# A seven-point convolution layer: queries, late weights and a gather moved, a product's columns reordered, scaled additions made plain

**Trace summary.** One profiled execution on the slowest core, in us unless ns is written; L12 is line 12 of the kernel. 1 busy time (PEld: TensorE's weight loads), 2 busy tenths in 40 slices (PEclk: granted clock), 3 DMA queues, 4 the chain that ended last, 5 costly groups with the idle time before them and its releaser, 6 DMA issues. The chain is left out here.

```text
span 522.7 us, 7089 instructions; the slowest of 8 cores (510.9 to 522.7 us)
## 1 busy us (share of the span) xinstructions
PE 443.3 (85%) x2645; PEld 329.3 (63%) x2645; DVE 289.4 (55%) x592; ACT 189.3 (36%) x365; POOL 60.1 (11%) x44
## 2 busy tenths in 40 slices
PE   2739991799879996789989899899998998889983
PEld 1338670666658774444677576667668996758551
DVE  4567858884885454346322420844305330997697
ACT  4265440516250221123631110613311221697395
POOL 7500120400000000003340000040000000120021
PEclk9969997799969997899968869989998999999998
DMA  8800000061326156405892052003376752000002
GB/s 248 279 1 1 1 1 0 1 186 54 115 63 177 52 131 166 125 7 153 240 345 89 0 126 60 1 0 157 145 207 128 159 111 82 0 2 1 2 13 80
DMA packets 33289, 48.47 MB, mean 93 GB/s; under 512 B 5512, under 2 KB 29032, under 8 KB 32424
## 3 DMA queue, kind: packets, MB, share of 16 engines
q1 hardware_dynamic: 32232, 46.78, 31.7%
q10 hardware_dynamic: 1024, 1.25, 0.8%
HBM read 30.03 MB, written 17.99 MB: 92 GB/s over the span
## 5 line engine op out<-in xcount | busy, mean ns | idle before, releaser
L162 PE MATMUL psum<-small_consts 128*128 128x320 f32 x186 | 62.3, 483 | 12.0 <-DMA small_consts<-small_in 9.6
L526 PE MATMUL psum<-stream_high,wconv_high 128*98 128x392 f32 (+1 forms) x184 | 65.2, 354 | 8.3 <-DVE stream_low L756 8.3
L526 PE MATMUL psum<-stream_low,wconv_high 128*98 128x392 f32 (+1 forms) x184 | 64.3, 349 | 0.0
L526 PE MATMUL psum<-stream_high,wconv_low 128*98 128x392 f32 (+1 forms) x184 | 64.2, 349 | 0.0
L162 PEld LDWEIGHTS psum<-small_consts 128*128 128x128 f32 x186 | 37.4, 211 | 29.3 <-issue 9.6
L567 PE MATMUL psum<-band,vt 112*32 112x336 f32 (+6 forms) x312 | 40.2, 642 | 11.4 <-DMA band<-image 7.9
L526 PEld LDWEIGHTS psum<-stream_high,wconv_high 128*98 128x98 f32 x184 | 31.7, 172 | 16.1 <-DVE stream_low L756 8.5
L567 PEld LDWEIGHTS psum<-band,vt 112*32 112x32 f32 x312 | 23.2, 136 | 27.8 <-issue 23.5
L526 PEld LDWEIGHTS psum<-stream_low,wconv_high 128*98 128x98 f32 x184 | 31.7, 172 | 5.2
L526 PEld LDWEIGHTS psum<-stream_high,wconv_low 128*98 128x98 f32 x184 | 31.6, 171 | 5.4
L1873 POOL CAST hq<-act 128x448 fp8e5<-128x448 f16 x14 | 10.1, 722 | 155.8 <-DVE act L2077 125.2
(11 more groups left out here) (287 smaller groups left out, 836.4 us busy)
## 6 DMA issues: line engine op xcount, KB each, us to landing
band<-image SPq DMA_DIRECT2D x30, 224.0 KB, 3.7
image<-prob SPq DMA_DIRECT2D x12, 392.0 KB, 4.3
turn<-rowf SPq DMA_DIRECT2D x6, 768.0 KB, 3.4
colin<-turn SPq DMA_DIRECT2D x12, 336.0 KB
m<-m_in SPq DMA_DIRECT2D x1, 3584.0 KB, 18.8
band<-image SPq DMA_DIRECT2D x12, 176.0 KB, 3.5
ma<-ma_in SPq DMA_DIRECT2D x1, 1624.0 KB, 22.1
band<-taps_in SPq DMA_DIRECT2D x1, 1372.0 KB, 11.9
```

The source lines that it names most:

```text
L162: nc.tensor.matmul(out[:, 0:WARM_COLS], s.k["ident"][:, :], s.small_consts[:, 0:WARM_COLS], start=True, stop=True)
L526: last = nc.tensor.matmul(ps(key)[0:2 * TAPS, 0:2 * pairs * QV], wconv[w][:, first:first + 2 * TAPS], rows if pairs == QC else rows[:, q0: ...
```

**Timings so far.**

| | us |
|---|---|
| median of 3 runs | 525.58 (524.38 to 526.79) |
| profiled execution | 524.72 |
| its span on the slowest core | 522.7 (cores: 510.9 to 522.7) |
| PE busy | 443.3 (85%) |
| DVE busy | 289.4 (55%) |
| ACT busy | 189.3 (36%) |
| POOL busy | 60.1 (11%) |

**Task.**

```python
def _L0_conv_ref(x, w_qkv, b_qkv, w_dm, b_dm, bias_table, w_proj, b_proj):
    NUM_HEADS, WIN, PAD = 3, 7, 3
    ...
    qkv = jnp.einsum('oc,bchw->bohw', w_qkv, x) + b_qkv[None, :, None, None]
    qkv = qkv.reshape(B, 3, nh, hd, H, W)
    q, k, v = (qkv[:, 0], qkv[:, 1], qkv[:, 2])
    qk = jnp.concatenate([(q * scale).reshape(B * nh, hd, H, W), k.reshape(B * nh, hd, H, W)], axis=1)
    attn = jax.lax.conv_general_dilated(qk, w_dm, (1, 1), padding=[(PAD, PAD), (PAD, PAD)], ...) + b_dm
    attn = attn.reshape(B, nh, WIN * WIN, H, W) + bias_table.T.reshape(1, nh, WIN * WIN, 1, 1)
    attn = jax.nn.softmax(attn, axis=2)
    v_pad = jnp.pad(v, ((0, 0), (0, 0), (0, 0), (PAD, PAD), (PAD, PAD)))
    vw = jnp.stack([v_pad[..., i // WIN:i // WIN + H, i % WIN:i % WIN + W] for i in range(WIN * WIN)], axis=3)
    out = jnp.sum(vw * attn[:, :, None], axis=3).reshape(B, C, H, W)
    return jnp.einsum('oc,bchw->bohw', w_proj, out) + b_proj[None, :, None, None]
```

**Modification.**

- In the common order, the queries of the next head stand ahead of the product at point one (before: ahead of that at two), the late weights behind the first product of the second head with its turn and normalise (before: behind the fifth product of the first head), and the second gather of a head behind the product at one rather than at 1/2.
- For the first head, chunks 1 and 3 of the queries are copied by DVE, 0 and 2 by ACT; ACT rounds the taps of the first point in its stream step. The pool starts its sums of taps when DVE's half-point sums are done.
- A product's columns are ordered (half of the image, row pair, column) where they were (row pair, half, column).
- The factor -1/2 of point zero is put into its taps. Additions into the logits are plain; at minus two the terms are multiplied in place by 2, 4 and 4 ahead of the additions for the phases 1, 2 and 3.

```diff
@@ -262,7 +262,8 @@
 SLOT = W // 4 + 2
 
 
-SCALE = {HALF_POINT: 32 / 45, ONE: -1 / 3, MINUS_ONE: 1 / 9, TWO: 1 / 36, MINUS_TWO: -1 / 60, ZERO: -1 / 2}
+SCALE = {HALF_POINT: 32 / 45, ONE: -1 / 3, MINUS_ONE: 1 / 9, TWO: 1 / 36, MINUS_TWO: -1 / 60}
+TAP_SCALE = {ZERO: -1 / 2}
 
 
 RUNS = [(h, p, 0, QC) for h in range(NH) for p in range(POINTS)][:WHOLE - POINTS]
@@ -288,14 +289,15 @@
     order = [("queries", 0), ("streams", 0), ("values", 0)] + [("streams", n) for n in range(1, AHEAD)]
     for r, (h, p, q0, n) in enumerate(RUNS):
         step = (r - FULL_RUNS) // (POINTS - WHOLE) if r >= FULL_RUNS else None
-        if p == AHEAD - 1 and h < last:
+        if p == ONE and h < last:
             order += [("queries", h + 1)]
         order += [("convolve", r)]
         if r == 0:
             order += [("values", 1)]
         if h and p == 0:
             order += [("turn", h - 1, i) for i in range(STEPS)] + [("normalise", h - 1, i) for i in range(STEPS)]
-            order += [("gather", h - 2, 1)] if h >= 2 else []
+        if h >= 2 and p == ONE:
+            order += [("gather", h - 2, 1)]
         if 0 < h < last and p == ZERO:
             order += [("gather", h - 1, 0)]
         if step == 0 and p == FIRST_GATHER:
@@ -306,7 +308,7 @@
             order += [("gather", last - 1, 1)]
         if r + AHEAD < NH * POINTS:
             order += [("streams", r + AHEAD)]
-        if r == AHEAD:
+        if r == POINTS:
             order += [("late_weights", 0)]
     order += [("turn", last, 1), ("normalise", last, 1)]
     for step in range(STEPS):
@@ -413,6 +415,7 @@
                     last = nc.gpsimd.memset(stream[n][:, :, 0:NT:NT - 1, :].bitcast(F32), 0.0)
                 last.then_inc(cleared, 1)
                 pool.wait_ge(raw_loaded, 16)
+                pool.wait_ge(taps_summed, 1)
                 nc.gpsimd.tensor_tensor(e1, tap[0], tap[2], ALU.add)
                 nc.gpsimd.tensor_tensor(o1, tap[1], tap[3], ALU.add)
                 nc.gpsimd.tensor_tensor(e1b, tap[4], tap[6], ALU.add).then_inc(ones_summed, 1)
@@ -522,10 +525,10 @@
                              for w, q in ((0, 0), (0, 1), (1, 0))]
                     for i, (k, j, w, q) in enumerate(steps):
                         first = ((FIRST_TAP[p] + k) * NJ + j) * 2 * TAPS
-                        rows = stream[q][:, p, j:j + NPR, k:k + QV].rearrange("p (a q) v -> p q a v", a=2)
+                        rows = stream[q][:, p, j:j + NPR, k:k + QV].rearrange("p (a q) v -> p a q v", a=2)
                         last = nc.tensor.matmul(ps(key)[0:2 * TAPS, 0:2 * pairs * QV],
                                                 wconv[w][:, first:first + 2 * TAPS],
-                                                rows if pairs == QC else rows[:, q0:q0 + pairs, :, :],
+                                                rows if pairs == QC else rows[:, :, q0:q0 + pairs, :],
                                                 start=(i == 0), stop=(i == len(steps) - 1))
                     last.then_inc(filled(key), 1)
 
@@ -620,7 +623,7 @@
                 return prob[:, :, step, 1:LIVE + 1].rearrange("p d (y e) -> p d y e", e=DY)[:, :, :, 0:WIN]
 
             def as_logits(tile, r):
-                return tile[0:2 * TAPS, 0:2 * RUNS[r][3] * QV].rearrange("t (q a v) -> t q a v", a=2, v=QV)
+                return tile[0:2 * TAPS, 0:2 * RUNS[r][3] * QV].rearrange("t (a q v) -> t q a v", a=2, v=QV)
 
             def summed_at(p):
 
@@ -645,10 +648,6 @@
                 def copy(out, in_):
                     return nc.scalar.activation(out, in_, ACT.Copy)
 
-                act.wait_ge(taps_summed, 1)
-                for k in range(SEGMENTS[HALF_POINT]):
-                    last = copy(short(0, HALF_POINT, k), at_point[HALF_POINT][k])
-                last.then_inc(taps_rounded, 1)
                 act.wait_ge(cleared, 1)
 
                 def values_out(part):
@@ -658,7 +657,7 @@
                             "p (i c) -> p i c", c=C)).then_inc(emptied(("v", k)), 1)
 
                 def qk_out(h):
-                    for c in range(4):
+                    for c in range(4) if h else (0, 2):
                         full(act, ("qk", h, c))
                         if h and c == 0:
 
@@ -678,17 +677,19 @@
 
                 def short_taps(p):
 
-                    if p in (ONE, MINUS_ONE):
+                    if p == HALF_POINT:
+                        act.wait_ge(taps_summed, 1)
+                    elif p in (ONE, MINUS_ONE):
                         act.wait_ge(ones_summed, p + 1)
                     elif p in (TWO, MINUS_TWO):
                         act.wait_ge(taps_summed, p - 1)
                     for k in range(SEGMENTS[p]):
-                        last = copy(short(0, p, k), at_point[p][k])
+                        last = nc.scalar.activation(short(0, p, k), at_point[p][k], ACT.Copy, scale=TAP_SCALE.get(p, 1.0))
                     last.then_inc(taps_rounded, 1)
 
                 def streams(n):
                     h, p = divmod(n, POINTS)
-                    if h == 0 and p:
+                    if h == 0:
                         short_taps(p)
                     act.wait_ge(stream_summed, n + 1)
                     if h:
@@ -754,6 +755,14 @@
 
                 def minus(out, a, b):
                     return nc.vector.tensor_tensor(out, a, b, ALU.subtract)
+
+                def queries_out():
+
+                    for c in (1, 3):
+                        full(dve, ("qk", 0, c))
+                        for src, dst in placed(0, c):
+                            last = nc.vector.tensor_copy(dst, src)
+                        last.then_inc(emptied(("qk", 0, c)), 1)
 
                 def half_sums():
                     link(combine(half_a, tap[3], 0.5, tap[2]))
@@ -815,7 +824,9 @@
                     if h == 0:
                         dve.wait_ge(taps_rounded, p + 1)
                         for k in range(SEGMENTS[p]):
-                            last = minus(short(1, p, k), at_point[p][k], short(0, p, k))
+                            last = nc.vector.scalar_tensor_tensor(
+                                out=short(1, p, k), in0=at_point[p][k], scalar=TAP_SCALE.get(p, 1.0),
+                                in1=short(0, p, k), op0=ALU.mult, op1=ALU.subtract)
                         last.then_inc(taps_ready, 1)
                         if p == ONE:
                             two_sums()
@@ -840,17 +851,18 @@
                         link(combine(total, src, SCALE[p], difference))
                         combine(difference, src, -SCALE[p], difference).then_inc(emptied(key), 1)
                         moved(dve, key)
-                        total, difference = as_logits(pair[1], r), as_logits(pair[0], r)
-                        for o in range(4):
-                            src = difference if o % 2 else total
-                            out, factor = phase(r, o), 2.0 ** o if p == MINUS_TWO else 1.0
-                            last = combine(out, src, factor, out)
+                        for o in (0, 1, 2, 3):
+                            terms = pair[0 if o % 2 else 1][:, at]
+                            if p == MINUS_TWO and o:
+                                link(nc.vector.tensor_scalar_mul(terms, terms, (None, 2.0, 4.0, 4.0)[o]))
+                            out = phase(r, o)
+                            last = nc.vector.tensor_tensor(out, out, as_logits(pair[0 if o % 2 else 1], r), ALU.add)
                         last.then_inc(combined, 1)
                         dve.wait_ge(combined, pairs_before(r) + 1)
                     elif p in (ZERO, INFINITY):
                         full(dve, key)
                         out = phase(r, 0 if p == ZERO else 3)
-                        combine(out, as_logits(ps(key), r), SCALE.get(p, 1.0), out).then_inc(emptied(key), 1)
+                        nc.vector.tensor_tensor(out, out, as_logits(ps(key), r), ALU.add).then_inc(emptied(key), 1)
 
                 def shift(h, step):
                     if h:
@@ -884,7 +896,9 @@
                 half_sums()
                 dve.wait_ge(cleared, 1)
                 for stage, h, *at in layer0_order():
-                    if stage == "streams":
+                    if stage == "queries" and h == 0:
+                        queries_out()
+                    elif stage == "streams":
                         streams(h)
                     elif stage == "convolve":
                         phases_out(h)
```

**Outcome.** Faster: a run takes 2.6% less time than it did.

The changed kernel takes 512.63 us (median of 4 runs, 508.97 to 513.43) against 525.22 us (524.38 to 526.79). That is 12.6 us, or 2.4%, faster by the medians. The ratio of all runs is 0.9743 (2.6%), with a 95% interval of 0.9689 to 0.9797. The forecast was 511 us.

A forecast was written before the change was run, and what follows sets the result against it. PE was taken to be held up by DVE's late start and by the gap ahead of the first transposes, its own work then setting them; 19 minus about 5 gives 14 to 15 us, so 511 us, range 503 to 521.

The forecast's parts named there:

- Its mechanism for the start: First layer's start: queries split between ACT and DVE, half-point sums free of the pool's additions; first stream 5 to 6 us earlier.
- Its largest step: Ahead of the first transposes: query wait and late weights leave that stretch; transposes at about 75 instead of 94.3, some 19 us.
- PE's own work then sets the turn, at about 75 us: First head: PE's 46.2 us of work, moved to a start near 28.5, decides when the first transposes come.
- 6.5 us of waiting for queries: Ahead of the first transposes: DVE's 6.47 us wait for the second head's queries leaves, as they are taken two products earlier.
- The part given back in the second head: Next head: DVE gains 8.1 us of late weights, loses a 6.39 us query wait, plus table loads and multiplications; about 5 us.
- two table loads of ACT: Second head: square roots now stand between exponentials and bring two table loads of 1.28 us.
- the work is only shifted: Experiments' theory A: DVE is one unbroken chain to the second head's transposes; only its start counts, moving work within is neutral.
- the gap of PE is won: Experiments' theory B: PE's idle time ahead of the first transposes, 14.1 us before, is what the change wins back.
- The forecast's first gather: First gather: the band's second half is cleared later, so it may wait some 2 us.
- plain additions as no gain: Logit additions: plain ones gain nothing over fused ones; the 902 ns of the logit form was given no change.
- the three multiplications as about 1 us per head: DVE, point minus two: three extra multiplications, about 1 us per head.
- the way to 529 us: Reordered columns slow logit accesses or products' reads: 12 us on DVE's path, late weights colliding in head two; slower given 0.06.

The follow-up runs named there:

- the start alone: Kernel before with query chunks 1 and 3 copied by DVE, first taps rounded in the stream step, pool's additions behind DVE's half-point sums: 519.81 us, ratio 0.9932.

**Why the prediction was right.**

**The main cause.** The time fell by 12.6 us because DVE, which feeds PE in the first layer, waits less for ACT, and because one wait of PE itself was filled. By kernels that carried parts of the change alone, the new start brings the end of the first layer forward by about 4 us (230.0 to 226.0 us on the same cores), the new order by 8.3 us (230.1 to 221.8), both by 12.7. The reordered columns and plain additions, with the added multiplications, take back 1.1, and 11.6 us are left.

The forecast was 14 to 15 us. Its mechanism for the start was right, its size a little off. Its largest step, 19 us won up to the first transposes of finished logits, missed: 11.4 us came. That the time still landed 1.6 us from the forecast is in part luck, since 5.4 us between the second and the third head's transposes had no term in it.

**The start was mis-sized by a little.** The forecast was a first stream (a sum of input columns, made by DVE) at about 25 us where it had been 30.70, and 5 to 6 us won. The slowest core began it at 23.31 us, but the first product won only 4.4 us on the mean of cores (33.9 to 29.5). The pool's additions had been moved out of DVE's half-point sums (0.57 us each, where several had taken 1.26). Now they run beside the stream's three sums, which take 1.05 to 1.41 us instead of 0.61, and beside the first rounding error of the taps (1.38 us instead of 0.56): 2.8 us given back. The pool's own additions take up to 1.38 us there and 1.02 alone. The Trainium skill, page "SBUF — State Buffer", section "SBUF: two separate sides", says that a VectorE operation with two SBUF inputs and a GpSimd operation that reads SBUF block each other on a shared port pair; the trace agrees, since DVE's same form is back at 0.60 us once the pool is done. With the start alone changed, the lead of 4.7 us was still 4.8 us at the last head's transposes.

**"PE's own work then sets the turn, at about 75 us" was the step that failed.** The first transposes came at 82.8 us on the mean of cores: behind the start, the stretch ahead of them shrank by 7.0 us and not by the 14 that follow from the forecast. Both parts of the step were off.

First, DVE still sets them, and PE waits 4.3 to 5.1 us for it. Taking 6.5 us of waiting for queries out of DVE's chain was counted as gain, but moving the queries forward puts ACT's 7 us of copies ahead of the tap rounding that DVE needs next: a wait of 5.9 us stands there instead. With only the queries moved back the first transposes came at 82.4 us, about the same. What moved them, behind the start, was the late weights (the constants of the later layers, 8.1 us of DVE's work) alone: put back, they made that 90.8 us, the 8 us of their own length.

Second, PE's own work ended later too. The forecast took it over from before as 46.2 us, to about 75. In the changed kernel PE stands 3.6 to 4.7 us (mean 4.1) ahead of the last moved query products, until ACT has copied logits out of PSUM. The clock granted behind that wait was 0.50, the 1.2 GHz level, from 45 to 50 us on the slowest core, where the kernel before had 1.00 in that stretch. PE is through with its products at 78.3 us on the mean. With only the queries moved back it has no such wait and is through at 73.1 us. So even with no wait for DVE the first transposes could not have come before 78 us.

**The part given back in the second head had the right size, but not for all of the stated reasons.** About 5 us was forecast; the distance from the first head's transposes to the second's grew from 47.7 to 52.8 us, 5.1 us. The forecast's terms were 8.1 us of late weights, less the 6.4 us wait for queries, with 2.6 us for two table loads of ACT and 1 us for multiplications. The table load among the late weights did not reach DVE: they took 8.1 us with it (98.3 to 106.4 us on one core) and 8.1 without. The second load stands behind the second head's transposes. On the other side the wait for ACT did not go whole, 1.7 us of it stayed. The two misses, 2.6 and 1.7 us, nearly cancel, so the agreement is in part luck.

The late weights' 8.1 us cost so little there because of the moved queries, and the other way round: DVE's work and ACT's 7 us of query copies now run at the same time. With the late weights put back, DVE waited 6.11 us for ACT at that place instead of 1.70, the first layer ended 4.9 us later and the ratio to the kernel before was 0.9921 (full change: 0.9743). With the queries put back, a DVE wait of 6.78 us returned, the layer ended 5.5 us later and the ratio was 0.9920. Each of these kernels still has one of the two moves, and both reach the second head's transposes at 139.0 and 139.2 us, no earlier than the start alone (137.2) with the 1.8 us that the columns, additions and multiplications cost up to there; with both moves it is 135.6. Either alone is worth nothing there, together 3.4 to 3.6 us. Neither "the work is only shifted" nor "the gap of PE is won" describes that.

**Left out: the gather.** The forecast gave no term to the moved gather (PE's sum of the values, its second half for the first head). But the kernel before had PE stand 3.5 to 4 us ahead of it, until ACT had added the next head's first product and freed a PSUM bank. Behind one more product that wait is gone. Putting it back cost 3.3 us between the second and the third head's transposes (35.4 to 38.7), 3.0 at the end of the layer. The forecast's first gather, on the other hand, was to wait some 2 us for its band; it waits 6.7 us on the slowest core. That is mostly hidden, since on most cores PE still had to wait for DVE, by up to 1.5 us, ahead of the second head's transposes. The stretch between the second and the third head's transposes shrank by 5.4 us in all (40.8 to 35.4). Part of the rest is the third head's queries: with the queries put back it took 37.2 us.

**Additions and columns.** The forecast took plain additions as no gain and the three multiplications as about 1 us per head. Both hold: a plain addition takes 931 ns, a fused one 930 in the kernel that has start and order changed and nothing else, and three multiplications of 394 ns are 1.2 us. With additions, columns and multiplications left as before, the stretch from the first product to the second head's transposes was 1.8 us shorter (104.3 against 106.1). The feared slowing of products by the new columns, named as the way to 529 us, came out reversed: a product became about 10% shorter. That brought little, since PE waits for DVE in the first two heads (its wait ahead of the first transposes grew from 0.8 to 4.3 us or more); between the second and the third head's transposes, ahead of which PE does not wait for DVE, 0.9 us was left of it.

**What to carry to other kernels.**

An operation moved forward in a common order leaves one queue position and takes another on every engine that has a share in it: before a vanished wait is counted as gain, look at what now stands behind the moved operation on that engine and who needs it next. Pair long work of one engine with long work of another; here 8 us of constants on DVE and 7 us of copies on ACT hid each other. Before an idle gap of the busiest engine is called its own, add up the chain of the engine that ended it.

**What the runs showed of the hardware.**

At the full granted clock a matmul's rate depended on how its moving operand was traversed. The same 392 elements of each partition, the same weights and output size, read as 14 x 2 x 14 with the half in the middle or as 28 rows of 14 in order: 49 against 54 starts in 10 us, which is 0.204 against 0.185 us each. Weights were loaded ahead of every one of them in both (168 and 165 ns at the median), so this is not a difference in loading. It is not DVE's additions either: the slower rate, 25 starts in 5 us, is there in a stretch of the kernel before in which DVE does nothing. At the 1.2 GHz level the two were alike, one start every 0.33 us. What in the traversal costs the time at the full clock, these runs do not settle.
